# A two-layer graph network on one core: TensorE packs the adjacency words as loaded, and the gathers come three behind each piece

## The chip, the cores and the metric

The kernel runs on one core of a Trainium2 chip. The metric is the device time of one execution in microseconds; the kernel before takes 981.84 us (median of 3 runs, 980.51 to 986.42). Its engines are TensorE (PE), VectorE (DVE), ScalarE (ACT), GpSimd (POOL) and SyncE (SP), which have queues of their own and meet at semaphores. SP and POOL issue most of the DMAs.

## The reference

`x` is 8192 x 128, `adj` an 8192 x 8192 matrix in float32 in which about one entry in 4096 is 1.0 and the others are 0. Two layers follow each other, each with a residual:

```python
h = jnp.maximum(_layernorm(x, axis=-1), 0.0)
x = x + _L0_gnn_ref(h, adj, L0_gnn_weight, L0_gnn_att_weight)
h = jnp.maximum(_layernorm(x, axis=-1), 0.0)
x = x + _L1_gnn_ref(h, adj, W_msg, b_msg, W_ih, W_hh, b_ih, b_hh)

# L0: attention over the neighbours, 4 heads of 32
wh = (h @ weight).reshape(n, H, 32)
e = leaky_relu(parent[:, None, :] + child[None, :, :], 0.2)
att = softmax(where(adj[..., None] > 0, e, NEG_BIG), axis=1)
out = einsum('njh,jhf->nhf', att, wh)

# L1: a message from the sum of the neighbours, and a GRU cell
agg = adj @ h
msg = relu(agg @ W_msg.T + b_msg)
out = gru_cell(msg, h, W_ih, W_hh, b_ih, b_hh)
```

## The kernel before

The matrix has 64 tiles of 128 rows. It is read once, 268 MB in all, to find where its few entries are; a row has some two neighbours. Everything else works on short lists of neighbours. Where the lists would not hold them, a general path at the end of the program computes the result instead; it is not taken with these inputs.

**Pieces.** A tile of 128 rows is loaded as two pieces of 4096 columns (2 MB each, 128 pieces). SP loads them into the four slots of `adj_in`, one DMA per piece, and loads piece n once ScalarE is done with piece n - 4 (`ind_done`).

**A piece on its way.** ScalarE (`indicate`, L666) reads the words as int32, writes relu(1 - word) as bf16 into `ind` (three buffers), so 1 where the entry is zero, and adds up the zeros of a row into `empty`. TensorE (`pack`, L922 and L925) multiplies that with `bit_w`, a diagonal of minus powers of two, and so packs 8 columns into one number with the index of the word in the low bits: 2 matmuls of 512 columns to start a tile and 16 more for its two halves, accumulated in PSUM. VectorE (`search`, L1389) takes the eight largest of each quarter, and `decode` and `largest` make the list of up to 16 neighbours `nbr` of it.

**The step.** Four tiles are a group, 16 groups; a step of the loop is one call of `body` on each engine. It works on four groups at once: letter c scans group s, t makes the lists of group s - 1 (`list_neighbours`, `list_edges`, `edge_indices`, and the same for the second layer in `count2` to `steps2`), b computes the logits of group s - 2, g aggregates group s - 3, normalises and writes its messages to `g_table`. The order on each engine is the order written in its `body`. On ScalarE the eight `scan`s are mixed with the short work of the other groups: `spread` stands ahead of the last scan, its third copy (L694) waits for TensorE's `maxima` (L957), and that for VectorE's `row_maximum` (L1488). On TensorE the fourth pack stands behind `maxima` and `neighbours2`, and the first one behind `aggregate`. VectorE is written out the same way; `link` makes it wait for its own last instruction.

**Gathers.** GpSimd gathers with indirect DMAs of 128 rows. Per step these are `values(s - 1)`, nine gathers of single words of `adj` (L557), and then `rows(s)`, twelve gathers of rows of `wh_table` (L539), one behind the other as soon as VectorE has given the indices (`idx2_done`, `idx_done`). VectorE asks for the rows in `child_logits` (L1470) of the next step. Four steps in the second half also issue eight gathers of `g_table` (`scan_rows`). Behind the loop come four early rows (`early_rows`, L566), the twelve gathers of the last group's rows (`rows_of_last`, L548), which wait for `first_indices` (L1461), then `values(NG - 2)`, two times four early rows, `values(NG - 1)` and four early rows.

**The end.** When the last group is through, VectorE folds all checks into one flag, `over`, which all engines read. Then the message phase runs: 16 groups, for each of which GpSimd gathers rows of `g_table` (L617), TensorE sums them and applies the GRU's matrices (L1137 to L1169), ScalarE and VectorE compute the gates.

## Time and profile before

| | us |
|---|---|
| median of the runs | 981.84 |
| runs, lowest to highest | 980.51 to 986.42 |
| span of the profiled execution | 1278.8 |
| stretch from the first to the last activation of a piece (L666), profiled | 24.1 to 958.2 |

The profile is of one execution and its span is 297 us longer than the median, so durations of single instructions and the order of things can be read from it, and sums over the span have to be brought to the median. In the tables an engine counts as busy while an instruction of its own runs. A matmul's end is modelled. "Another core or an unknown queue" and "remote" mean that the profile found no increment that released the wait.

### The profile page before, as it was taken

How to read it: one execution, taken by the hardware profiler on the slowest of the kernel's cores; microseconds unless marked ns; L12 is line 12 of the kernel's file. 1: busy time of each engine (PE TensorE's matmuls, PEld its weight loads, DVE VectorE, ACT ScalarE, POOL GpSimd, SP SyncE). 2: the span in 40 equal slices, each digit the busy share in tenths (PEclk: the TensorE clock that was granted, in tenths of full speed). 3: DMA queues.
4: the chain of work that ended last, by engine and by line, in shares of the span. 5: the costliest groups of instructions: out<-in, count | busy, mean ns of one | idle time of the engine just before them, and what ended most of it. 6: DMA issues, size and time to landing. Idle time of an engine off the chain costs nothing.

```text
span 1278.8 us, 12294 instructions
## 1 busy us (share of the span) xinstructions
PE 730.5 (57%) x3331; PEld 439.4 (34%) x3381; DVE 744.5 (58%) x3128; ACT 654.5 (51%) x667; POOL 508.6 (40%) x518
## 2 busy tenths in 40 slices
PE   2665447374764747647372726363736454329987
PEld 1443224142432424324141414141414342106643
DVE  7577438484774847748472819383846451127754
ACT  2767518293774937748381809191923122005532
POOL 3110461433426234262435261727255447730360
PEclk9878767685877768777685767676767577659998
DMA  9999928685977969878684858686810002211121
GB/s 318 421 420 423 415 98 344 263 364 209 418 315 297 377 250 415 324 292 349 269 367 145 359 202 334 236 335 233 328 36 19 26 25 51 52 37 34 53 71 34
DMA packets 55750, 305.51 MB, mean 239 GB/s; under 512 B 13825, under 2 KB 31442, under 8 KB 39296
## 3 DMA queue, kind: packets, MB, share of 16 engines
q1 hardware_dynamic: 27936, 274.74, 52.9%
q0 software_dynamic: 17152, 23.15, 6.7%
q10 hardware_dynamic: 10592, 6.82, 1.8%
q8 instruction: 28, 0.46, 0.2%
q14 instruction: 42, 0.34, 0.1%
HBM read 295.65 MB, written 12.71 MB: 241 GB/s over the span
## 4 chain that ended last, share of the span: by engine, by line
another core or an unknown queue 29%; DVE 27%; PE 20%; ACT 11%; issue 8%; DMA 4%; POOL 1%; ACTq 0%; DVEq 0%; POOLq 0%
ACT ind L666 7%; PE ps L925 4%; DVE cand L1389 3%; DVE list_arena L1565 3%; DMA x<-in_x 2%; PE ps L1137 2%; PE ps L970 1%; DVE rows_in L1505 1%; PE ps L971 1%; PE ps L972 1%; PE ps L1160 1%; PE ps L904 1%; PE ps L1162 1%; PE ps L1161 1%
## 5 line engine op out<-in xcount | busy, mean ns | idle before, releaser
L666 ACT ACTIVATE ind<-adj_in 128x4096 bf16<-128x4096 int32 x128 | 461.8, 3608 | 18.1 <-PE ps L925 6.6
L925 PE MATMUL ps<-ind,bit_w 128*128 128x512 bf16 x993 | 318.2, 460 | 194.2 <-ACT ind L666 161.1
L557 POOL DMA_INDIRECT val<-in_adj,val_idx x144 | 151.7, 1054 | 421.7 <-DVE val_idx L1599 351.0
L925 PEld LDWEIGHTS ps<-ind,bit_w 128*128 128x128 bf16 x1024 | 114.5, 114 | 366.5 <-ACT ind L666 175.1
L1389 DVE MAX8 cand<-ps 128x8 f32<-128x256 f32 x256 | 91.1, 418 | 197.2 <-remote 184.3
L539 POOL DMA_INDIRECT rows_in<-wh_table,idx x180 | 180.9, 1005 | 62.3 <-issue 62.3
L617 POOL DMA_INDIRECT adj_in<-g_table,idx x96 | 93.6, 975 | 105.5 <-PE ps L1139 69.3
L694 ACT COPY pm<-ps 128x32 f32<-128x32 f32 x16 | 3.0, 185 | 233.2 <-remote 232.6
L970 PE MATMUL ps<-rows_in,ident 128*128 128x132 f32 x120 | 37.7, 412 | 59.3 <-DVE rows_in L1505 59.2
L957 PE MATMUL ps<-pm,own 128*128 128x8 f32 x128 | 24.5, 320 | 73.0 <-issue 58.9
L1719 DVE TENSOR_SCALAR adj_in<-iota,edge_row,val 128x128 f32<-128x128 f32 x128 | 34.2, 346 | 47.6 <-remote 33.8
L922 PE MATMUL ps<-idx_r,idx_w 128*128 128x512 bf16 x112 | 54.2, 484 | 10.2 <-ACT ind L666 8.3
L580 POOL DMA_DIRECT2D wh_table<-rows_in x16 | 12.2, 760 | 108.6 <-DVE rows_in L1343 108.6
L970 PEld LDWEIGHTS ps<-rows_in,ident 128*128 128x128 f32 x120 | 29.2, 299 | 71.7 <-DVE rows_in L1505 71.7
L813 ACT ACTIVATE ownT<-ps,bias_in 128x512 f32<-128x512 f32 x16 | 11.0, 687 | 83.0 <-remote 53.2
L957 PEld LDWEIGHTS ps<-pm,own 128*128 128x128 f32 x128 | 23.2, 271 | 79.9 <-issue 64.8
L1160 PE MATMUL ps<-ownT,wT 128*128 128x512 f32 x32 | 19.6, 698 | 49.3 <-ACT ownT L813 29.3
L691 ACT COPY pm<-pm 128x32 f32<-128x32 f32 x16 | 3.5, 218 | 76.8 <-issue 44.4
L1565 DVE TENSOR_TENSOR list_arena<-iota,off 128x1024 bf16<-128x1024 f32 x32 | 38.0, 1229 | 5.1 <-issue 4.5
L971 PE MATMUL ps<-rows_in,ident 128*128 128x132 f32 x120 | 34.2, 382 | 1.1 <-issue 1.1
L972 PE MATMUL ps<-rows_in,ownT 128*128 128x132 f32 x120 | 33.5, 375 | 1.0 <-issue 1.0
L944 PE MATMUL ps<-cm_rest,ownT 128*128 128x70 f32 x128 | 22.9, 337 | 18.3 <-issue 15.9
(299 smaller groups left out, 1586.2 us busy)
## 6 DMA issues: line engine op xcount, KB each, us to landing
adj_in<-in_adj SPq DMA_DIRECT2D x128, 2048.0 KB
wh_table<-rows_in POOLq DMA_DIRECT2D x16, 264.0 KB, 8.5
g_table<-t_buf ACTq DMA_DIRECT2D x16, 256.0 KB
out<-rows_in SPq DMA_DIRECT2D x16, 256.0 KB
rows_in<-wh_table,idx POOLq DMA_INDIRECT x180
val<-in_adj,val_idx POOLq DMA_INDIRECT x144
adj_in<-g_table,idx POOLq DMA_INDIRECT x112
ind<-g_table,idx POOLq DMA_INDIRECT x16
```

The costliest lines, as they stand in the source:

```text
L539: nc.gpsimd.indirect_dma_start(out=rows_in[:, s % 2, t, k, :], out_offset=None, in_=wh_table, in_offset=bass.IndirectOffsetOnAxis(ap=idx[: ...
L557: nc.gpsimd.indirect_dma_start(out=val2[:, s, k:k + 1], out_offset=None, in_=adj_values, in_offset=bass.IndirectOffsetOnAxis(ap=val_idx2[: ...
L617: nc.gpsimd.indirect_dma_start(out=edges_in[:, n % RING2, k, :], out_offset=None, in_=g_table, in_offset=bass.IndirectOffsetOnAxis(ap=idx2 ...
L666: nc.scalar.activation(ind[:, (tile * 2 + half) % IND, :], adj_in[:, slot, 0:b - a].bitcast(I32), ACT.Relu, bias=1.0, scale=-1.0, accum_ou ...
L922: nc.tensor.matmul(o, idx_w[:], idx_r[:, u * HALF:(u + 1) * HALF], start=True, stop=False)
L925: ins = nc.tensor.matmul(o, bit_w[:, b, :], ind[:, (tile * 2 + half) % IND, c0:c0 + HALF], start=False, stop=(b == BITS - 1))
L957: ins = nc.tensor.matmul(ps_pm[:, t, :], own[:, par, t, :], pm[:, t, :], start=True, stop=True)
L970: nc.tensor.matmul(o, ident[:], rows_of(s)[:, t, 0, :], start=True, stop=False)
L971: nc.tensor.matmul(o, ident[:], rows_of(s)[:, t, 1, :], start=False, stop=False)
L972: ins = nc.tensor.matmul(o, ownT[:, par, t, :], rows_of(s)[:, t, 2, :], start=False, stop=True)
L1389: ins = V.max(cand[:, t, j * 8:(j + 1) * 8], ps[:, (t % 2) * 2 + j // 2, a:b])
L1565: V.tensor_tensor(after_off[:, h], iota[:].unsqueeze(1).to_broadcast([P, 2 * G, P]), off2[:, h].rearrange("p k g -> p (k g)").unsqueeze(2) ...
```

## The change

**Slots.** `ind` is gone. The slots are five: the four of `adj_in` and the first part of a new tile `extra`, which also holds a scratch for ScalarE's output (`unread`, two buffers of bytes), the first gathered edges and later `h2T`. Piece n lies in slot (n + 2) mod 5. SP loads piece n when both TensorE and ScalarE are done with piece n - 5.

**TensorE** reads the slot itself: the upper 16 bits of each word as bf16 (every second bf16 element), 1.0 for an entry of 1.0. `bit_w` is positive now and the constant row that turned zeros into bits is gone. The matmuls are as many and as large as before. It waits for the piece's own DMA.

**ScalarE** runs the same activation for its sum only; the output, in bytes, is read by nobody. It no longer waits for TensorE.

**VectorE** marks two equal neighbours in a list (`twice`) as a further check, keeps the number found per row (`found`) and tests at the end that zeros and neighbours add up to 8192.

**GpSimd** issues `rows(s)` ahead of `values(s - 1)`, and each three gathers wait for one more piece to be counted: the rows for pieces 5, 6, 7 and 8 of step s + 1, the values for pieces 1, 2 and 3 of the step after, 21 gathers in all. For the last groups the count asked for is cut at 128, the last piece.

```diff
-SLOTS = 4
-
-
+SLOTS = 5
+SHIFT = 2
...
-        adj_in = sb("adj_in", [P, SLOTS, PIECE])
-        ind = sb("ind", [P, IND + 1, N // 2], BF16)
+        adj_in = sb("adj_in", [P, SLOTS - 1, PIECE])
+        extra = sb("extra", [P, N])
+        adj_slot = [adj_in[:, n, :] for n in range(SLOTS - 1)] + [extra[:, 0:PIECE]]
+        unread = extra[:, PIECE:PIECE + PIECE // 2].bitcast(U8).rearrange("p (b c) -> p b c", b=2)
...
+        twice = late[:, :, 0:K - 1]
         count = sb("count", [P, 3, G])
-        total = sb("total", [P, G])
+        found = sb("found", [P, T])
...
-                def load(tile, half, slot):
-                    a, b = CUT[half], CUT[half + 1]
-                    sp.dma_start(adj_in[:, slot, 0:b - a], adj[bass.ds(tile * P, P), a:b]).then_inc(adj_sem[slot], 16)
+                def load(n):
+                    a, b = CUT[n % 2], CUT[n % 2 + 1]
+                    slot = (n + SHIFT) % SLOTS
+                    sp.dma_start(adj_slot[slot], adj[bass.ds(n // 2 * P, P), a:b]).then_inc(adj_sem[slot], 16)
 
                 for c in range(0, T // XC, 2):
                     sp.dma_start(x1[:, c * XC:(c + 1) * XC, :], x_rows[:, c * XC:(c + 1) * XC, :]).then_inc(x_in[c], 16)
                 for n in range(SLOTS):
-                    load(n // 2, n % 2, n)
+                    load(n)
...
                 for n in range(SLOTS, 2 * T):
-                    sp.wait_ge(ind_done, n - SLOTS + 1)
-                    load(n // 2, n % 2, n % SLOTS)
+                    sp.wait_ge(pack_done, n - SLOTS + 1)
+                    sp.wait_ge(zeros_done, n - SLOTS + 1)
+                    load(n)
...
+                def piece(s, n):
+                    pool.wait_ge(zeros_done, min((s + 1) * 2 * G + n, 2 * T))
+
                 def rows(s):
                     if s >= 2:
                         pool.wait_ge(agg_mm, s - 1)
                     pool.wait_ge(idx_done, s + 1)
                     pool.sem_inc(passed_pool, 1)
                     for t in range(G):
+                        if s >= 1:
+                            piece(s, 5 + t)
                         for k in range(3):
...
                 def values(s):
                     pool.wait_ge(idx2_done, s + 1)
                     for k in range(E2):
+                        if s < NG - 2 and k % 3 == 0:
+                            piece(s + 1, 9 + k // 3)
...
                 for s in range(1, NG - 1):
+                    rows(s)
                     values(s - 1)
-                    rows(s)
...
-                pool.wait_ge(ind_done, 2 * T - 3)
+                pool.wait_ge(zeros_done, 2 * T - 4)
+                pool.wait_ge(pack_done, 2 * T - 4)
                 early_rows(SCAN_PRE)
-                pool.wait_ge(ind_done, 2 * T)
+                pool.wait_ge(zeros_done, 2 * T)
+                pool.wait_ge(pack_done, 2 * T)
...
-                def indicate(s, t, half):
-                    tile = s * G + t
-                    slot = (2 * t + half) % SLOTS
-                    if tile * 2 + half >= IND:
-                        act.wait_ge(pack_done, tile * 2 + half - IND + 1)
-                    act.wait_ge(adj_sem[slot], (s * 2 + (2 * t + half) // SLOTS + 1) * 16)
-                    a, b = CUT[half], CUT[half + 1]
-                    nc.scalar.activation(ind[:, (tile * 2 + half) % IND, :], adj_in[:, slot, 0:b - a].bitcast(I32), ACT.Relu, bias=1.0, scale=-1.0,
-                                         accum_out=empty[:, bass.ds(tile * 2 + half, 1)]).then_inc(ind_done, 1)
+                def count_zeros(s, t, half):
+                    n = (s * G + t) * 2 + half
+                    slot = (n + SHIFT) % SLOTS
+                    act.wait_ge(adj_sem[slot], (n // SLOTS + 1) * 16)
+                    if n >= 2:
+                        act.wait_ge(zeros_done, n - 1)
+                    nc.scalar.activation(unread[:, n % 2], adj_slot[slot].bitcast(I32), ACT.Relu, bias=1.0, scale=-1.0,
+                                         accum_out=empty[:, n:n + 1]).then_inc(zeros_done, 1)
...
+                    if q == 0:
+                        act.wait_ge(pack_done, 2 * T - 2)
...
-                        pe.wait_ge(ind_done, tile * 2 + half + 1)
+                        n = tile * 2 + half
+                        slot = (n + SHIFT) % SLOTS
+                        upper = adj_slot[slot].bitcast(BF16).rearrange("p (c two) -> p c two", two=2)[:, :, 1]
+                        pe.wait_ge(adj_sem[slot], (n // SLOTS + 1) * 16)
...
-                                ins = nc.tensor.matmul(o, bit_w[:, b, :], ind[:, (tile * 2 + half) % IND, c0:c0 + HALF],
+                                ins = nc.tensor.matmul(o, bit_w[:, b, :], upper[:, c0:c0 + HALF],
...
-                    V.tensor_scalar(bit_w[:, b, :], ident[:], -float(1 << (b + IBITS)), None, ALU.mult)
+                    V.tensor_scalar(bit_w[:, b, :], ident[:], float(1 << (b + IBITS)), None, ALU.mult)
...
+                    V.tensor_tensor(twice, nbr[:, :, 0:K - 1], nbr[:, :, 1:K], ALU.is_equal)
                     V.tensor_scalar(send[:, :, 0:KR], nbr[:, :, 2:K], float(NEI0 - 1), 0.0, ALU.subtract, ALU.max)
                     V.tensor_scalar(first2[:, :, 0], nbr[:, :, 0], float(NEI0 - 1), 0.0, ALU.subtract, ALU.max)
                     link(V.tensor_scalar(first2[:, :, 1], nbr[:, :, 1], float(NEI0 - 1), None, ALU.subtract))
-                    V.tensor_reduce(checks[:, 2, bass.ds(s, 1)], nbr[:, :, K - 1], AX.X, ALU.max)
                     V.tensor_reduce(rest[:], valid[:, par, :, 2:K], AX.X, ALU.add).then_inc(rest_done, 1)
+                    V.tensor_tensor(twice, twice, valid[:, par, :, 1:K], ALU.mult)
+                    link(V.tensor_reduce(checks[:, 2, bass.ds(s, 1)], nbr[:, :, K - 1], AX.X, ALU.max))
+                    V.tensor_reduce(checks[:, 5, s:s + 1], twice, AX.XY, ALU.max)
...
-                    V.tensor_reduce(total[:], valid[:, par], AX.X, ALU.add)
+                    V.tensor_reduce(found[:, tiles(s * G)], valid[:, par], AX.X, ALU.add)
...
+                dve.wait_ge(zeros_done, 2 * T)
+                rows_seen = unsure[:].rearrange("p q e -> p (q e)")[:, 0:T]
+                V.tensor_reduce(over[:, 6:7], empty[:], AX.X, ALU.max)
+                link(V.tensor_reduce(rows_seen, empty[:].rearrange("p (t h) -> p t h", h=2), AX.X, ALU.add))
+                link(V.tensor_tensor(rows_seen, rows_seen, found[:], ALU.add))
+                V.tensor_reduce(over[:, 7:8], rows_seen, AX.X, ALU.max)
+                V.tensor_reduce(over[:, 8:9], rows_seen, AX.X, ALU.min)
+                link(V.tensor_reduce(over[:, 0:6], checks[:], AX.X, ALU.max))
```

## Rows read from the trace of the kernel before

**Rows 1.** Page, part 1: engine, busy us (share of the span), number of instructions.

```profile
PE 730.5 (57%) x3331; PEld 439.4 (34%) x3381; DVE 744.5 (58%) x3128; ACT 654.5 (51%) x667; POOL 508.6 (40%) x518
```

**Rows 2.** Page, part 4: the chain that ended last, shares of the span by engine.

```profile
another core or an unknown queue 29%; DVE 27%; PE 20%; ACT 11%; issue 8%; DMA 4%; POOL 1%; ACTq 0%; DVEq 0%; POOLq 0%
```

**Rows 3.** Windows: stretch, its us, busy us of PE, PEld, DVE, ACT, POOL, clock, DMA share, GB/s.

```profile
162.00:181.00 19.00, 7.46 (x26) 3.87 (x26) 8.11 (x34) 0.00 (x0) 14.73 (x15) 0.68 0.32 108
...
532.34:589.86 57.52, 33.60 (x157) 19.53 (x158) 36.13 (x165) 35.63 (x31) 21.14 (x21) 0.73 0.78 311
...
647.64:716.27 68.63, 34.41 (x156) 19.95 (x158) 35.97 (x164) 34.80 (x31) 28.74 (x29) 0.65 0.67 261
...
532.34:554.50 22.16, 16.85 (x97) 9.62 (x96) 18.00 (x83) 21.09 (x19) 10.19 (x10) 0.92 1.02 423
```

**Rows 4.** Chain of waits in one step (520 to 582 us): start, us, what.

```profile
552.02 2.43 another core or an unknown queue
...
556.42 15.10 another core or an unknown queue
```

**Rows 5.** Timeline 558 to 572 us: start, us, engine, line, instruction, [idle before].

```profile
558.60 1.91 PE L925 MATMUL ps<-ind,bit_w 128*128 128x512 bf16 x4
...
562.33 0.38 PE L925 MATMUL ps<-ind,bit_w 128*128 128x512 bf16 x1 [1.05 <-issue]
...
562.46 0.99 POOL L539 DMA_INDIRECT rows_in<-wh_table,idx  x1 [0.30 <-issue]
...
571.64 0.18 ACT L694 COPY pm<-ps 128x32 f32<-128x32 f32 x1 [14.84 <-remote]
...
571.65 1.43 DVE L1389 MAX8 cand<-ps 128x8 f32<-128x256 f32 x4 [15.23 <-remote]
```

**Rows 6.** Waits: engine, line, instruction <- releaser: us in total, times, longest us.

```profile
ACT pm L694 <- remote: 232.6, 15, 26.0
...
PE ps L925 <- ACT ind L666: 161.1, 18, 23.9
```

**Rows 7.** ScalarE: the activation of a piece (by its line), and two copies.

```profile
L666 ACT ACTIVATE ind<-adj_in x128: 3599/3602/3624, 24.1 to 954.6; 128x4096 bf16<-128x4096 int32 x128
...
L666 ACT ACTIVATION_READ_ACCUMULATOR ind<-adj_in x128: 185/187/205, 27.7 to 958.1; 128x1 f32 x128
...
  PE ps L925: 6.6, 1
...
L679 ACT COPY hT<-ps 128x512 f32<-128x512 f32 x16 | 9.1, 566 | 14.6 <-PE ps L982 7.9 <-remote 6.7
...
L694 ACT COPY pm<-ps 128x32 f32<-128x32 f32 x16 | 3.0, 185 | 233.2 <-remote 232.6 <-PE ps L957 0.6
```

**Rows 8.** TensorE by lines: tiles, shapes, count | busy us, mean ns | idle before.

```profile
L925 PE MATMUL ps<-ind,bit_w 128*128 128x512 bf16 x993 | 318.2, 460 | 194.2 <-ACT ind L666 161.1 <-issue 29.8 <-DVE rows_in L1343 0.2
...
L970 PE MATMUL ps<-rows_in,ident 128*128 128x132 f32 x120 | 37.7, 412 | 59.3 <-DVE rows_in L1505 59.2
```

**Rows 9.** Timeline of VectorE in list_neighbours.

```profile
536.61 0.16 DVE L1428 TENSOR_SCALAR first<-nbr 128x4 f32<-128x4 f32 x1
...
536.68 0.16 DVE L1429 TENSOR_SCALAR first<-nbr 128x4 f32<-128x4 f32 x1
...
536.88 0.16 DVE L1430 TENSOR_REDUCE checks<-nbr 128x1 f32<-128x4 f32 x1
```

**Rows 10.** Chain of waits from 954 to 1279 us.

```profile
by line: another core or an unknown queue 42.6%; PE ps L1137 7.2%; PE ps L1160 4.4%; PE ps L1162 4.2%; PE ps L1161 4.2%; PE ps L1139 3.6%; PE ps L1148 3.2%; PE ps L1155 3.2%; issue 2.4%; PE ps L1152 2.4%; PE ps L1169 2.1%; ACT adj_in L712 1
...
954.62 3.72 ACT ind L666 x2
```

**Rows 11.** Timeline of GpSimd around the last group's first indices.

```profile
950.48 0.94 POOL L566 DMA_INDIRECT adj_in<-g_table,idx  x1 [0.30 <-issue]
...
969.94 1.00 POOL L548 DMA_INDIRECT adj_in<-wh_table,idx  x1 [18.52 <-DVE idx L1461]
```

**Rows 12.** VectorE, the read of the last group's rows: count, ns, first and last start.

```profile
L1470 DVE TENSOR_TENSOR cm<-adj_in,valid x1: 201/201/201, 1015.7 to 1015.7; 128x48 f32<-128x48 f32 x1
```

More of the change, by code:

```diff
@@ L10 @@
 I32 = mybir.dt.int32
+U8 = mybir.dt.uint8
 ALU = mybir.AluOpType
@@ L54 @@
 EARLY = SCAN_PRE + PRE
-IND = 3
 FIRST_SCAN = NG // 2 + 2
@@ L136, in gat_gru_kernel @@
         idx = sb("idx", [P, G, 3], I32)
-        checks = sb("checks", [P, 5, NG])
-        over = sb("over", [P, 14])
+        checks = sb("checks", [P, 6, NG])
+        over = sb("over", [P, 20])
         unsure = sb("unsure", [P, NG, E2])
         late = sb("late", [P, G, K])
+        twice = late[:, :, 0:K - 1]
         count = sb("count", [P, 3, G])
-        total = sb("total", [P, G])
+        found = sb("found", [P, T])
         spill = sb("spill", [P, 2, G + 2])
@@ L225, in gat_gru_kernel @@
         own2 = adj_in[:, 3, 0:4 * G * G * P // 2].rearrange("p (b h k r) -> p b h k r", b=2, h=2, k=2 * G)
-        edges_first = ind[:, IND, :].bitcast(F32).rearrange("p (b k d) -> p b k d", b=4, k=G)
+        edges_first = extra[:, PIECE + PIECE // 2:].rearrange("p (b k d) -> p b k d", b=4, k=G)
         rows_last = adj_in[:, 3, 0:3 * G * TW].rearrange("p (g k c) -> p g k c", g=G, k=3)
@@ L231, in carve @@
             return a[:, k * G * D:(k + n) * G * D].rearrange("p (b c) -> p b c", b=n)
-        h2T = ind[:].rearrange("p b c -> p (b c)").bitcast(F32).rearrange("p (q c) -> p q c", q=NG)
+        h2T = extra[:].rearrange("p (q c) -> p q c", q=NG)
         late_arena = rows_in[:].rearrange("p a g k c -> p (a g k c)")
@@ L258, in gat_gru_kernel @@
         adj_row = adj_in[:, 0:2, :].rearrange("p s c -> p (s c)")[:, 0:N]
-        all_rows = ind[:].rearrange("p b c -> p (b c)").bitcast(F32).rearrange("p (t d) -> p t d", t=T)
+        all_rows = extra[:].rearrange("p (t d) -> p t d", t=T)
         gen_max = gen[:, 0:4 * P].rearrange("p (h i) -> p h i", h=H)
@@ L723, in scan @@
                     def scan(t, half):
-                        indicate(s, t, half)
+                        count_zeros(s, t, half)
                         if isinstance(s, int) and s < 2:
@@ L1536, in count2 @@
                     link(V.tensor_scalar(late[:], nbr[:], float(NEI0 + HN), None, ALU.is_ge))
-                    V.tensor_reduce(total[:], valid[:, par], AX.X, ALU.add)
+                    V.tensor_reduce(found[:, tiles(s * G)], valid[:, par], AX.X, ALU.add)
                     link(V.tensor_reduce(count[:, 1, :], late[:], AX.X, ALU.add))
-                    V.tensor_tensor(count[:, 2, :], total[:], count[:, 1, :], ALU.subtract).then_inc(counted2, 1)
+                    V.tensor_tensor(count[:, 2, :], found[:, tiles(s * G)], count[:, 1, :], ALU.subtract).then_inc(counted2, 1)
                     V.tensor_scalar(send2[:, :, 0:K], nbr[:], float(NEI0), 0.0, ALU.subtract, ALU.max)
@@ L1683, in _ @@
                 weigh(NG - 1, (NG - 1) % 2)
-                V.tensor_reduce(over[:, 5:6], empty[:], AX.X, ALU.max)
-                link(V.tensor_reduce(over[:, 0:5], checks[:], AX.X, ALU.max))
-                for n, bound in enumerate((0.5, float(1 << IBITS), float(NEI0), P + 0.5, 0.5, PIECE + 0.5)):
-                    V.tensor_scalar(over[:, 7 + n:8 + n], over[:, n:n + 1], bound, None, ALU.is_ge)
+                dve.wait_ge(zeros_done, 2 * T)
[6 more added lines that the diff above has]
+                link(V.tensor_reduce(over[:, 0:6], checks[:], AX.X, ALU.max))
+                for n, bound in enumerate((0.5, float(1 << IBITS), float(NEI0), P + 0.5, 0.5, 0.5, PIECE + 0.5, N + 0.5)):
+                    V.tensor_scalar(over[:, 10 + n:11 + n], over[:, n:n + 1], bound, None, ALU.is_ge)
+                V.tensor_scalar(over[:, 18:19], over[:, 8:9], N - 0.5, None, ALU.is_le)
                 link(V.tensor_scalar(unsure[:], edge_row2[:], 0.5, None, ALU.is_ge))
@@ L1694, in _ @@
                 link(V.scalar_tensor_tensor(out=unsure[:], in0=val2[:], scalar=0.0, in1=unsure[:], op0=ALU.is_gt, op1=ALU.subtract))
-                link(V.tensor_reduce(over[:, 6:7], unsure[:].rearrange("p q e -> p (q e)"), AX.X, ALU.min))
-                link(V.tensor_scalar(over[:, 13:14], over[:, 6:7], -0.5, None, ALU.is_le))
-                V.tensor_reduce(over1[:], over[:, 7:14], AX.X, ALU.max).then_inc(over_done, 1)
+                link(V.tensor_reduce(over[:, 9:10], unsure[:].rearrange("p q e -> p (q e)"), AX.X, ALU.min))
+                link(V.tensor_scalar(over[:, 19:20], over[:, 9:10], -0.5, None, ALU.is_le))
+                V.tensor_reduce(over1[:], over[:, 10:20], AX.X, ALU.max).then_inc(over_done, 1)
                 dve.wait_ge(over_mm, 1)
```

6 lines of the change are left out of this document (1 added, 5 removed).

## The prediction

> **What bounds the kernel now.** I read the engine table first [rows 1]. No engine is busy for 60% of the span, so none of them alone is the bound. The chain that ended last [rows 2] says where the span went: 29%, 372 us of 1278.8, stands under "another core or an unknown queue". There is one core, so this is time in which an engine waited for an increment that the profile could not date. The rest of the chain is 1278.8 - 372 = 907 us. The median of the runs is 981.8 us, 297 us less than the profiled span, so most of the 372 us belongs to the profiled execution alone, and 981.8 - 907 = 75 us of it are left in a plain run. This is my base: sums are made on the chain and brought to the median through these 75 us.
>
> Next, one step of the loop (four tiles, eight pieces). By the windows [rows 3] a plain step takes 57.5 us and a step that also issues eight scan gathers takes 68.6 us: eight gathers more, 11.1 us more, 1.39 us each, close to POOL's spacing of 1.30 us from start to start (1.00 and 0.30, [rows 5]). In the chain of one step [rows 4] the unknown waits are 2.43 and 15.10 us, 17.5 together, so the step's own work is 57.5 - 17.5 = 40.0 us, nearly all of it DVE in program order. While POOL issues its gathers without a break, the matmuls of a pack come singly, 0.38 us and then 1.05 us of nothing, 1.43 us apart instead of 0.48 [rows 5], and ACT's third copy of `spread` and DVE's search of tile 2 get their releases together at 571.64 us, once the burst is over [rows 5]; in the whole run that copy waited 232.6 us so [rows 6]. So a burst of gathers holds TensorE's progress up. In the profiled run that costs 17.5 us a step; in a plain run at most a fifth of it is left.
>
> DMA is the other side. A step moves 311 GB/s x 57.5 us = 17.9 MB, and the loop's busy stretches move 423 GB/s at a share of 1.02 [rows 3]. A step can therefore not be shorter than 42.3 us, against 40.0 us for the chain. DVE's own work lies under DMA's by 2.3 us.
>
> **The change, part by part.**
> ScalarE. The 128 activations stay, with a byte as output instead of bf16: 3.60 us and 0.19 us for the sum before and after [rows 7]. That the width of the output doesn't matter I take from the copies: 480 more columns of four bytes cost 566 - 185 = 381 ns, 0.79 ns a column, and the bf16 activation takes 3602 / 4096 = 0.88. The bounds are 0.79 and 0.88 ns, so 3.2 to 3.6 us a piece. ACT's wait for the pack (6.6 us in all, [rows 7]) goes. Nothing of it is on the path: ACT has 8 x 3.79 = 30.3 us of a step of 42 in counts.
>
> TensorE. It packs as soon as the piece lands and not 3.8 us later. In the loop this is hidden, since the packs wait for their place in PE's program behind DVE's results; the 161 us that packs waited for ACT [rows 6] are nearly all ACT's resume after the unknown wait. At the last piece it is on the path: -3.6 us. The count of matmuls is the same (1024 and 128), and so is their size. New is the moving operand, every second bf16 of a word. No row shows such a read. Lower bound: the present 460 ns [rows 8]. Upper bound: twice the time, as the operand spans twice the bytes. I take the lower one, for the fp32 operand beside it also comes in words of four bytes, 132 columns in 412 ns [rows 8], with two records to a matmul, which is no sign of a slow read. The Trainium skill, page "SBUF — State Buffer", section on the port swizzle with its note on "cachelines", says that stepping costs nothing as long as at least two elements are taken from each 16 bytes, which holds for steps of up to 8 bf16; here the step is 2. By that rule the term is zero; no run here shows it yet.
>
> Slots. Five instead of four, but a slot is free only when both PE and ACT are done. Before, ACT alone freed it and PE could lag three pieces behind in `ind`. By the order of the step a pack ends about 4.7 us after the count of the same piece would have freed its slot, and one slot more gives 42.3 / 8 = 5.3 us. The two cancel: 0, with its own rival below.
>
> VectorE. `list_neighbours` gets two small operations and one reduction with a link: two of 0.07 to 0.10 us at the spacing of unlinked ones, 0.20 for the step over a link and 0.12 or so for the reduction itself [rows 9], 0.5 us a step. It lies under DMA's 42.3 us (40.5 against 42.3). Without that cover it is 0.5 x 16 = 8 us. The sums ahead of `over` are some six operations, 1 to 2 us, while POOL's last gathers are out.
>
> POOL in the loop. The same 21 gathers, 12 of rows and 9 of values, in threes behind pieces 5 to 8 and then 1 to 3 of the next step. Rows are asked for by DVE four pieces later, about 20 us, so their landing stays hidden. What may go is the holding up of PE. Of the 75 us left in a plain run I give the loop its part of the unknown waits: the part behind the last count holds 42.6% of 325 us, 138 us [rows 10], the loop 234 of 372, so 47 us. In the window from 162 to 181 us ACT counts nothing [rows 3]; it lies in the third step, so 13 steps follow. In these DMA's bound takes 2.3 us each, 30 us, which no order of gathers gives back. 47 - 30 = 17 us can go. Bounds: 0 and 47.
>
> POOL at the end. Here the pacing costs. Before, POOL had finished its rows, values and early rows at 951.4 us and sat idle for 18.5 us until the first indices of the last group, 969.9 us [rows 11]. Now the last three gathers of rows come after the last count (958.3 us, [rows 10]), and the nine values and four early rows behind them: 16 x 1.30 = 20.8 us, to 979.1 us, so the last group's rows start 9.2 us later. DVE asks for them at 1015.7 us [rows 12], less some 22 us of unknown waits on the way [rows 10], about 994; they would land at 979.1 + 12 x 1.30 + 2 = 997. POOL then has values, early rows, values and early rows again before the message rows, which all engines wait for. I take +8 us, bounds 0 and 17 (all thirteen gathers).
>
> Sum: 981.8 - 17 (loop) - 3.6 (last pack) + 8 (POOL's end) = 969.2 us.
>
> **The rivals.**
> A. Faster by the sum above: the loop comes down to DMA's rate. For it: 1.39 us per gather in the step, and DMA's share of only 0.78 in a plain one [rows 3]. Against it: most of that is the profiled execution's own. 938 to 972 us; 969 is the sum. Chance 0.45.
> B. The loop is at DMA's bound already, and the 47 us are refills and short waits that no pacing touches. Then only the end counts: 981.8 - 3.6 + 8 = 986 us. Chance 0.32, 972 to 992 us, the lower part where a few us of the loop go.
> C. On the slower side: slots hang on PE's program. The last pack of a step stands behind `maxima`, which needs DVE's row maximum; the slots of its two pieces are then freed late. It decides as soon as a pack ends more than a piece (5.3 us) and the spare of the ring later than even spacing asks; 2 us of idle DMA a step are 13 x 2 = 26 us, with the end 981.8 + 26 + 4 = 1012 us. Chance 0.16, from 993 to 1020 us.
> D. The stepped read costs. At twice the time, the 64 pack matmuls that read a piece take 64 x 0.24 = 15.4 us more of a step at 2.4 GHz (half the 0.48 us of the slow stretch in [rows 5]). Even if only a third of it reaches the path it is 5.1 x 13 = 66 us: 1048 us. The rule of the skill named above speaks against it. Chance 0.07.
>
> **How the numbers follow.** The prediction is A's 969 us. Its own range is 938 to 972 us. The range for all reaches from 938 (all 47 us of the loop go, with little lost at the end) to 1006, which takes in B and the nearer part of C; left out are D, C's far part and what may lie under 938, 0.18 together. A measurement of this kernel tells about 1% from no change. Faster by over 1% (under 972): 0.45. Within 1% (972 to 992): 0.32. Slower by over 1%: C and D, 0.23.
>
> **What the profile of the changed kernel would show.** For A: gathers in threes with gaps between them, unknown waits in a step well under 17.5 us, DMA's share in the loop over 0.78, a plain step under 57.5 us, and no new wait of SP for packs. For B: the same share of DMA in its busy stretches and a shorter profiled span, but the same median. For C: DMA's share falls while SP waits for PE's pack. For D: the pack matmul's mean over 460 ns at the same clock. At the end: some 20 gathers without a break behind the last count, and the last group's rows from about 9 us later, counted from the last count. ACT's piece at 3.6 us and DVE's step 0.5 us longer test the small terms. The prediction is wrong by its main step if the unknown waits shrink and the median does not, for then they were never in a plain run.

## The result and the profile after

The changed kernel takes 982.94 us (median of 20 runs, 979.84 to 992.92) where the kernel before took 976.97 us beside it (median of 20, 969.72 to 986.42). The ratio is 1.0064 (95%: 1.0043 to 1.0084): slower by 0.6%, less than the 1% that counts here as a move, but clear of zero, and on the other side of where the prediction put it (969 us). The prediction also started from the 981.84 us of its three runs; over 20 runs the same kernel stands at 977. Medians and ratios leave out executions far above the others of their kernel: of the 130 of the kernel before on record 1277.25, 1052.64 and 1001.68 us, of e1 1068.08 and of e8 982.00.

Page of the changed kernel, span 983.5 us: part 1 (as [rows 1]), from part 2 the DMA row (busy tenths in 40 slices of 24.6 us), and part 4's shares by engine (as [rows 2]).

```profile
PE 700.1 (71%) x3381; PEld 439.5 (45%) x3381; DVE 757.2 (77%) x3181; ACT 658.7 (67%) x667; POOL 524.9 (53%) x518
...
DMA  9999976999999999999999999999992111233332
...
PE 34%; DMA 29%; DVE 10%; issue 10%; ACT 9%; POOL 6%; ACTq 0%; POOLq 0%; DVEq 0%; SPq 0%
```

The span fell from 1278.8 to 983.5 us and "another core or an unknown queue" is gone from the chain, while the time of the runs rose. Busy times are nearly those of [rows 1]: 757.2 us on DVE where there were 744.5, 658.7 on ACT where there were 654.5. The two profiles therefore do not compare two kernels; they compare an unusual execution with an ordinary one. The kernel before, profiled once more (experiment `e5_before_again`), shows what an ordinary one is: span 970.4 us, the run's time 972.23. Its page, part 1 and the shares of part 4:

```profile
PE 687.1 (71%) x3331; PEld 428.6 (44%) x3381; DVE 750.4 (77%) x3128; ACT 658.1 (68%) x667; POOL 528.1 (54%) x518
...
DMA 41%; PE 22%; ACT 15%; DVE 9%; issue 7%; POOL 5%; ACTq 0%; POOLq 0%; DVEq 0%
```

From here on "before" means this second profile. The loop, from 300 to 700 us, in the columns of [rows 3]; before, then after:

```profile
300.00:700.00 400.00, 283.13 (x1383) 174.07 (x1409) 326.53 (x1460) 317.38 (x269) 226.80 (x214) 0.81 1.00 404
```

```profile
300.00:700.00 400.00, 287.23 (x1425) 180.45 (x1423) 332.95 (x1494) 317.50 (x267) 221.00 (x213) 0.80 1.00 403
```

DMA is busy all of the time in both, at 404 and 403 GB/s. Nothing was there to be won by spreading gathers. The pacing itself did what it says, as POOL's waits in the changed kernel show (total us, times, longest):

```profile
POOL val L567 <- ACT extra L677: 69.3, 30, 5.3
```

The loss is behind the loop. GpSimd's timeline in the changed kernel, then in the version with the old gathers (`e2_pack_alone`). Columns: start, us, instruction, [idle before]. L567/L563 are `values`, L583/L579 the scan gathers, L547 `rows(14)`, L576 the early rows, L556/L554 the last group's rows, L629/L625 the first gather of the message phase.

```profile
725.13 1.00 POOL L567 DMA_INDIRECT val<-in_adj,val_idx  x1 [1.61 <-ACT extra L677]
...
729.03 0.96 POOL L583 DMA_INDIRECT edges_more<-g_table,idx  x1 [0.30 <-issue]
...
753.78 1.00 POOL L547 DMA_INDIRECT rows_in<-wh_table,idx  x1 [1.71 <-ACT extra L677]
...
757.69 1.00 POOL L567 DMA_INDIRECT val<-in_adj,val_idx  x1 [0.30 <-issue]
...
775.80 1.02 POOL L556 DMA_INDIRECT adj_in<-wh_table,idx  x1 [0.30 <-issue]
...
831.81 0.94 POOL L576 DMA_INDIRECT adj_in<-g_table,idx  x1 [0.30 <-DVE over_i L1724]
838.35 0.94 POOL L629 DMA_INDIRECT adj_in<-g_table,idx  x1 [5.60 <-DMA g_table<-t_buf]
```

```profile
711.40 0.96 POOL L579 DMA_INDIRECT edges_more<-g_table,idx  x1 [0.30 <-issue]
...
728.77 1.16 POOL L563 DMA_INDIRECT val<-in_adj,val_idx  x1 [7.28 <-DVE val_idx L1612]
...
763.25 1.00 POOL L554 DMA_INDIRECT adj_in<-wh_table,idx  x1 [1.78 <-DVE idx L1474]
...
827.30 0.94 POOL L625 DMA_INDIRECT adj_in<-g_table,idx  x1 [5.60 <-DMA g_table<-t_buf]
```

With the old order GpSimd has run out of work by 721 us and waits 7.28 us for DVE's indices; the last group's rows start when DVE has them. With the paced order the same eight scan gathers begin at 729.03 and not at 711.40 us, behind `values(12)`, which wait for counts (the last time 1.61 us); later it issues without a break from 753.78 to 832.75 us, 58 gathers, and the last group's rows start behind the queue. VectorE had their indices ready 11.4 us before:

```profile
764.27 0.17 DVE L1478 CAST idx<-first 128x8 int32<-128x8 f32 x1
```

The chain of waits of the changed kernel behind the last count (start, us, what) is GpSimd's queue up to the landing of the last values:

```profile
749.30 3.72 ACT extra L677 x2
760.29 1.00 POOL val L567
...
775.80 1.02 POOL adj_in L556
...
825.40 1.00 POOL val L567
826.70 2.32 DMA val<-in_adj,val_idx
```

From the landing of the last values the rest is the same in both kernels: VectorE's flag, the last group's messages, their write to `g_table` and then the first message gather, 9.3 us behind that landing (829.02 to 838.35 us, and 817.97 to 827.30 in e2).

Two marks measure this in every kernel below: L, where ScalarE reads the sum of its last count (0.2 us before the count's end), and M, the start of the first message gather. From M to the end of the span all take 145 to 146.4 us, but for e7 (147.6) and e11 (158.0). Each mark is from one profiled execution: L alone lies between 747.3 and 754.4 us in kernels whose loops turn out alike, so its 3.3 us in the table tell nothing, and the 10.2 us of M - L are what is followed up.

| kernel | us (median) | ratio to before | L | M | M - L |
|---|---|---|---|---|---|
| before, again | 973.73 | 0.9969 (0.9922 to 1.0016) | 749.5 | 824.9 | 75.4 |
| after | 982.94 | 1.0064 (1.0043 to 1.0084) | 752.8 | 838.4 | 85.6 |

### The profile page after: what moved, and what is told of

Same layout as the page of the kernel before. It is cut to its first block, busy times and chain, and to the rows that moved or that the text cites. A ratio compares the mean times of both kernels' runs of the same rounds, so it can differ in the third digit from the quotient of the medians.

```text
span 983.5 us, 12536 instructions
## 1 busy us (share of the span) xinstructions
PE 700.1 (71%) x3381; PEld 439.5 (45%) x3381; DVE 757.2 (77%) x3181; ACT 658.7 (67%) x667; POOL 524.9 (53%) x518
## 4 chain that ended last, share of the span: by engine, by line
PE 34%; DMA 29%; DVE 10%; issue 10%; ACT 9%; POOL 6%; ACTq 0%; POOLq 0%; DVEq 0%; SPq 0%
DMA adj_in<-in_adj 16%; PE ps L941 11%; DMA extra<-in_adj 8%; ACT extra L677 6%; DMA x<-in_x 3%; PE ps L1153 3%; POOL val L567 2%; PE ps L1004 2%; PE ps L960 2%; PE ps L917 2%; DVE cand L1403 2%; PE ps L938 2%; PE ps L1155 1%; PE ps L1177 1%; PE ps L1176 1%
## 5 line engine op out<-in xcount | busy, mean ns | idle before, releaser
L677 ACT ACTIVATE extra<-adj_in 128x4096 uint8<-128x4096 int32 x102 | 368.4, 3612 | 63.1 <-DMA adj_in<-in_adj 62.3
L547 POOL DMA_INDIRECT rows_in<-wh_table,idx x180 | 192.8, 1071 | 165.2 <-issue 133.6
L941 PE MATMUL ps<-adj_in,bit_w 128*128 128x512 bf16 x816 | 234.9, 431 | 1.0 <-DMA adj_in<-in_adj 0.9
L567 POOL DMA_INDIRECT val<-in_adj,val_idx x144 | 146.9, 1020 | 110.5 <-ACT extra L677 69.3
L941 PEld LDWEIGHTS ps<-adj_in,bit_w 128*128 128x128 bf16 x816 | 87.0, 107 | 122.3 <-issue 44.0
L629 POOL DMA_INDIRECT adj_in<-g_table,idx x96 | 98.7, 1029 | 34.5 <-issue 28.6
L677 ACT ACTIVATE extra<-extra 128x4096 uint8<-128x4096 int32 x26 | 93.9, 3610 | 14.1 <-DMA extra<-in_adj 14.0
L941 PE MATMUL ps<-extra,bit_w 128*128 128x512 bf16 x208 | 60.8, 429 | 0.0
L1004 PE MATMUL ps<-wT,hT 128*128 128x128 f32 x128 | 30.4, 412 | 29.6 <-ACT hT L690 29.6
L1004 PEld LDWEIGHTS ps<-wT,hT 128*128 128x128 f32 x128 | 26.0, 302 | 31.3 <-ACT hT L690 31.3
L960 PEld LDWEIGHTS ps<-cm_rest,ownT 128*128 128x128 f32 x128 | 28.3, 323 | 20.7 <-DVE cm_rest L1490 20.2
L941 PEld LDWEIGHTS ps<-extra,bit_w 128*128 128x128 bf16 x208 | 22.1, 106 | 30.8 <-issue 10.9
```

Source lines behind the costliest of these rows:

```text
L547: nc.gpsimd.indirect_dma_start(out=rows_in[:, s % 2, t, k, :], out_offset=None, in_=wh_table, in_offset=bass.IndirectOffsetOnAxis(ap=idx[: ...
L567: nc.gpsimd.indirect_dma_start(out=val2[:, s, k:k + 1], out_offset=None, in_=adj_values, in_offset=bass.IndirectOffsetOnAxis(ap=val_idx2[: ...
L629: nc.gpsimd.indirect_dma_start(out=edges_in[:, n % RING2, k, :], out_offset=None, in_=g_table, in_offset=bass.IndirectOffsetOnAxis(ap=idx2 ...
L677: nc.scalar.activation(unread[:, n % 2], adj_slot[slot].bitcast(I32), ACT.Relu, bias=1.0, scale=-1.0, accum_out=empty[:, n:n + 1]).then_in ...
L941: ins = nc.tensor.matmul(o, bit_w[:, b, :], upper[:, c0:c0 + HALF], start=False, stop=(b == BITS - 1))
L960: ins = nc.tensor.matmul(ps_c[:, t].rearrange("p k c -> p (k c)"), ownT[:, par, t, :], cm_rest[:, t].rearrange("p k c -> p (k c)"), start= ...
```

## The experiments

Each ratio is to runs of the kernel before on the same chip, with its 95% interval. The kernels of a call share those runs; across calls only ratios should be compared. The times of the kernel before fall into two heaps: of the 127 executions used, 64 lie between 969 and 976 us and 41 between 979 and 983. Its median in a call (973.7 to 979.0 us) depends on how many fell into each, and a ratio leans by a few tenths of a per cent with it: `e5_before_again`, the same kernel word for word, comes out at 0.9969. Its profiled execution (972.23 us) is of the lower heap; no profile shows what the upper one does differently.

**The two halves of the change.** `e1_pacing_alone` is the kernel before with the new order and waits of the gathers (on `ind_done`); `e2_pack_alone` is the changed kernel with the old ones.

```diff
# e1, onto before (order rows(s), values(s - 1) too)
+                        if s >= 1:
+                            piece(s, 5 + t)
+                        if s < NG - 2 and k % 3 == 0:
+                            piece(s + 1, 9 + k // 3)
# e2, onto after: these four lines out
-                    rows(s)
-                    values(s - 1)
+                    values(s - 1)
+                    rows(s)
```

> The kernel before with the changed order and pacing of the gathers alone (the piece they wait for is ScalarE's ind_done); TensorE still packs from ind, four slots. Theory 1 (the loop is at DMA's rate whatever the gathers do, and the pacing costs at the end because it pushes 13 gathers, 17 us of GpSimd, behind the last piece): 8 to 17 us slower, ratio 1.008 to 1.017, and a profiled span near the median with GpSimd busy without a break for over 50 gathers behind the last activation. Theory 2 (the pacing is neutral and the five slots that hang on TensorE cost it): ratio 1.000. Theory 3 (my forecast's: pacing relieves the loop by 17 us, the end costs 8): ratio 0.99.

> The changed kernel with the order and the timing of the gathers of the kernel before: values, then rows, as soon as their indices are there. Theory 1: the pack's part is neutral in the loop and gives the 3.7 us of the last piece: ratio 0.994 to 0.998 to the kernel before, and the profiled span is far over the median again, with unknown waits of 15 us and more a step. Theory 2: 1.006, as slow as the whole change. Theory 3: over 1.00, since the relief of the loop is missing.

Measured: e1 987.17 us, 1.0104 (1.0040 to 1.0168, five runs), L 747.3, M - L 84.7. e2 974.81 us, 0.9975 (0.9943 to 1.0007), L 749.9, M - L 77.4. So the pacing carries the whole loss and the pack part none of it; if anything the pack part gains a quarter of a per cent, which isn't clear of zero. Both halves leave L where it was. Against its expectation e2's profile has no unknown waits and a span of 973.4 us, though its gathers come in the old bursts: the first sign that the profile of the kernel before was the unusual thing. All its twelve runs lie between 971.8 and 977.5 us, the changed kernel's twenty between 979.8 and 992.9, so this pair shows the loss without the two heaps. No run takes the waits and the new order of rows and values apart; "pacing" stands for both.

**Where in the pacing.** `e3_end_unpaced` takes the waits and the new order away from the last groups only (`rows(14)`, `values(13)`); `e4_loop_pacing_alone` does the same to e1.

```diff
-                        if s >= 1:
+                        if 1 <= s < NG - 2:
...
-                        if s < NG - 2 and k % 3 == 0:
+                        if s < NG - 3 and k % 3 == 0:
...
-                    rows(s)
-                    values(s - 1)
+                    if s == NG - 2:
+                        values(s - 1)
+                    rows(s)
+                    if s < NG - 2:
+                        values(s - 1)
```

> The changed kernel, but values(13) and rows(14) go as in the kernel before, values first and unpaced; all other steps are paced. Theory 1: the 6 to 10 us at the end come back and the 3.7 us of the earlier pack show: ratio 0.993 to 0.998. Theory 2: 1.006, nothing comes back, for the loss is in the loop. Theory 3: 0.98.

> The kernel before with pacing in the loop only, the last groups' values(13) and rows(14) unpaced and in the old order. It tells what pacing does to the loop by itself. Theory 1 and theory 2: ratio 1.000 within 0.003. Theory 3: 0.98. By every theory its profile shows the loop of the kernel before without the unknown waits of the bursts, and I expect DMA's share at 1.0 in it and steps of 43 to 46 us.

Measured: e3 982.59 us, 1.0050 (1.0022 to 1.0078), M - L 85.1; e4 983.62 us, 1.0071 (1.0032 to 1.0110), M - L 83.1. Neither gets the loss back. By these two alone it could have been the pacing inside the loop. GpSimd's timeline of e3 shows why it wasn't: `values(13)` still start late.

```profile
736.61 1.01 POOL L567 DMA_INDIRECT val<-in_adj,val_idx  x1 [0.30 <-issue]
...
769.97 2.19 POOL L556 DMA_INDIRECT adj_in<-wh_table,idx  x1 [0.31 <-issue]
```

At 736.61 us, with 0.30 us of idle before them, against 728.77 us in e2 with 7.28 us of idle: `values(12)`, still paced, and the eight scan gathers behind them had already filled the queue. With values first, `rows(14)` then come last in that full queue, and VectorE waits 5.7 us for them ahead of its last lists. `e10_pacing_to_step_11` therefore ends the pacing at `rows(11)` and `values(10)`.

```diff
-                        if s >= 1:
+                        if 1 <= s < NG - 4:
...
-                        if s < NG - 2 and k % 3 == 0:
+                        if s < NG - 5 and k % 3 == 0:
...
-                    rows(s)
-                    values(s - 1)
+                    if s >= NG - 4:
+                        values(s - 1)
+                    rows(s)
+                    if s < NG - 4:
+                        values(s - 1)
```

> The whole change, but order and pacing end with rows(11) and values(10); from values(11) on, the gathers go as before, values first and at once. If the loss of the pacing lies in what it defers to the last steps, where GpSimd has no idle time left, this kernel is as fast as the pack alone: 0.996 to 0.999, and from the last activation to the first gather of the message rows it takes 77 us as there and not 85. If pacing costs in the loop as well, it stays near 1.005.

Measured: 973.83 us, 0.9986 (0.9957 to 1.0015), L 748.6, M 824.98, M - L 76.4. Its timeline has the idle back:

```profile
727.16 1.15 POOL L567 DMA_INDIRECT val<-in_adj,val_idx  x1 [5.41 <-DVE val_idx L1619]
...
761.67 1.00 POOL L556 DMA_INDIRECT adj_in<-wh_table,idx  x1 [1.52 <-DVE idx L1481]
```

That places the loss, by M - L of one profile each and by the times (0.9986 against 1.0064, in different calls): pacing up to `rows(11)` and `values(10)` costs nothing and brings nothing, and the pacing behind it costs what the change lost, 85.6 - 76.4 = 9.2 us of M - L.

**Was the premise true?** `e5_before_again` is the kernel before, word for word.

> The kernel before, word for word, profiled a second time. If bursts of gathers hold TensorE up in a profiled execution, its span is again near 1279 us with unknown waits of 15 us and more a step. The kernel with the pack alone has the same bursts and a profiled span of 973 us, so I rather expect that the first profile was of a disturbed execution: a span near 977 us, DMA's share at 1.0 in the loop and the last activation of a piece ending at 747 to 755 us.

Measured: span 970.4 us (against 1278.8), no unknown waits; median 973.73 us. The twelve row gathers come in the same burst as in [rows 5], from 559.44 to 573.87 us, and TensorE in the same stretch (start, us, instruction):

```profile
559.17 4.00 PE L925 MATMUL ps<-ind,bit_w 128*128 128x512 bf16 x11
...
564.53 1.03 PE L925 MATMUL ps<-ind,bit_w 128*128 128x512 bf16 x4
...
567.85 1.90 PE L925 MATMUL ps<-ind,bit_w 128*128 128x512 bf16 x8 [1.22 <-ACT ind L666]
```

Eleven matmuls in 4.00 us are 0.36 us each, eight in 1.90 us are 0.24, in the middle of the burst; in [rows 5] they came 1.43 us apart. A burst does not hold up TensorE in an ordinary execution. One of the 33 plain runs of the kernel before in this call took 1277.25 us, so executions of that length occur, and rarely. That it is the same kind as the one first profiled isn't shown: its granted clock is recorded as 1.0 of full speed, the profiled one's as 0.746.

**How DMA-bound is the loop?** `e9_more_dve` puts nine of one comparison of `count2` where there was one, each waiting for the one before, in every step of e2.

```diff
-                    link(V.tensor_scalar(late[:], nbr[:], float(NEI0 + HN), None, ALU.is_ge))
+                    for _ in range(9):
+                        link(V.tensor_scalar(late[:], nbr[:], float(NEI0 + HN), None, ALU.is_ge))
```

> The pack alone, with VectorE's comparison that fills late in count2 done nine times in place of once, each linked: some 8 x 0.24 = 1.9 us more of VectorE in every step, in line with its other work. If the loop is at DMA's rate, the 13 steps behind the start hide nearly all of it and only what repeats behind the last piece can show (1.9 us): ratio to the kernel before 0.997 to 1.001. If VectorE's order sets the step, 25 us and more: over 1.02.

The window from 300 to 700 us in e2 and in e9:

```profile
300.00:700.00 400.00, 282.99 (x1423) 177.74 (x1421) 330.81 (x1494) 318.45 (x270) 224.45 (x214) 0.80 1.00 402
...
300.00:700.00 400.00, 283.71 (x1427) 177.01 (x1425) 348.58 (x1570) 319.13 (x271) 229.20 (x215) 0.81 1.00 403
```

Measured: 972.99 us, 0.9978 (0.9949 to 1.0006), the same as e2's 0.9975. DVE's busy time in the window rises from e2's 330.81 to 348.58 us, 17.8 us over nine steps or 2.0 us a step, and DMA moves 403 GB/s where e2 has 402. So VectorE has at least 2.0 us of slack a step, and the 0.5 us that the change gave it is free.

**When the pack starts.** `e6_pack_behind_count` lets TensorE wait for ScalarE's count of the piece, as before, and not for its DMA.

```diff
-                        pe.wait_ge(adj_sem[slot], (n // SLOTS + 1) * 16)
+                        pe.wait_ge(zeros_done, n + 1)
```

> The pack alone, but TensorE waits for ScalarE's count of the piece (zeros_done) and not for the piece's DMA, as in the kernel before. If the loop is at DMA's rate, only the last piece shows it: TensorE 3.6 us later there, and 0 to 3.7 us of it in the time, since GpSimd's gathers set the end: ratio to the kernel before 0.998 to 1.001, where the pack alone had 0.9975. If the early pack relieves the loop, over 1.005.

Measured: 974.55 us, 0.9974 (0.9936 to 1.0012), M - L 77.0 against e2's 77.4. Packing at the piece's landing is worth nothing, at the last piece too, and the rows say why. TensorE's last pack and VectorE's search of it, in e2, then in e6; below them the search in the kernel before:

```profile
748.81 1.97 PE L937 MATMUL ps<-extra,bit_w 128*128 128x512 bf16 x8
...
754.86 1.43 DVE L1399 MAX8 cand<-ps 128x8 f32<-128x256 f32 x4
```

```profile
748.16 1.98 PE L937 MATMUL ps<-extra,bit_w 128*128 128x512 bf16 x8 [1.80 <-ACT extra L673]
...
752.36 1.43 DVE L1399 MAX8 cand<-ps 128x8 f32<-128x256 f32 x4
```

```profile
753.32 1.42 DVE L1389 MAX8 cand<-ps 128x8 f32<-128x256 f32 x4 [1.72 <-PE ps L925]
```

Counted from L, e2's last pack starts 1.1 us before and e6's 0.3 us behind, so the lead is 1.4 us and not 3.8: TensorE still had the piece before to pack. And VectorE begins the search 5.0 us behind L in e2 and 4.5 in e6, in both without idle time, for it is busy with the lists of the other tiles. In the kernel before it had waited 1.72 us for the pack, which is all that a sooner pack could have given.

**The fifth slot.** `e7_four_slots` gives e2 four slots, each still freed by both engines.

```diff
-SLOTS = 5
-SHIFT = 2
+SLOTS = 4
+SHIFT = 0
...
-        adj_in = sb("adj_in", [P, SLOTS - 1, PIECE])
-        adj_slot = [adj_in[:, n, :] for n in range(SLOTS - 1)] + [extra[:, 0:PIECE]]
+        adj_in = sb("adj_in", [P, SLOTS, PIECE])
+        adj_slot = [adj_in[:, n, :] for n in range(1, SLOTS)] + [extra[:, 0:PIECE]]
```

> The pack alone with four slots in place of five, each freed by TensorE and ScalarE both. It asks what the fifth slot is worth. If slots that hang on TensorE's program were a danger with five, four must show it clearly: DMA's share in the loop under 0.97 and 10 us and more. If the ring has spare room, the ratio stays within 0.003 of the pack alone's 0.9975. I expect 1.005 to 1.02: a slot less takes 5.5 us of a spare of some 5 to 9.

The same window in e7:

```profile
300.00:700.00 400.00, 280.83 (x1389) 177.38 (x1415) 327.98 (x1489) 317.03 (x270) 224.25 (x213) 0.79 1.00 399
```

Measured: 981.89 us, 1.0045 (1.0011 to 1.0080), L 755.6 against 749.9, M - L 76.8. With four slots tied to TensorE L comes 5.7 us later, the loop moves 399 GB/s for 402, and the time is 0.7% above e2's. DMA's share still reads 1.00, where under 0.97 was expected. The fifth slot pays for the tie to TensorE; that it brings more than that no run shows.

**A better end.** In e2's end GpSimd issues `values(14)`, eight early rows, `values(15)`, four early rows. The chain to `over` needs the values, the early rows are needed only afterwards. `e8_values_sooner` sends `values(15)` ahead of the last eight; `e12_before_values_sooner` makes the same move in the kernel before. `e11_early_rows_later` goes on from e8 and puts the last eight early rows into the message phase, just ahead of the rows of their groups.

```diff
# e8 onto e2, and e12 onto before
                 values(NG - 2)
                 early_rows(SCAN_PRE + 1)
-                early_rows(SCAN_PRE + 2)
                 values(NG - 1)
+                early_rows(SCAN_PRE + 2)
# e11 onto e8, with the wait for these rows moved along
-                early_rows(SCAN_PRE + 2)
-                early_rows(SCAN_PRE + 3)
...
+                        if q in (SCAN_PRE + 2, SCAN_PRE + 3):
+                            early_rows(q)
                         message_rows_of(q, 0)
```

> The pack alone with the old gathers, and at the end values(15) ahead of the early rows of group 10 (order: values 14, early rows 9, values 15, early rows 10, early rows 11). In the pack alone the indices of values(15) are there at 798.9 us and its first gather starts at 804.7, and the flag that all engines wait for hangs on its last. If GpSimd's queue sets the end, the flag comes 5 us earlier and the kernel takes 5 us less: ratio 0.990 to 0.994 to the kernel before. If the end is set elsewhere, it stays at 0.9975.

> The kernel with values(15) sooner (0.9917), and the early rows of groups 10 and 11 issued in the message phase, just ahead of those groups' other rows. There the first gather of the message rows started at 826.5 us, right behind these eight, while the last rows of g_table had been written some 4 us before. If GpSimd's queue sets the start of the message phase, 4 us are gained: 0.986 to 0.990. If the message phase then waits for the eight gathers, nothing: 0.992.

> The kernel before with one change: at the end values(15) is issued ahead of the early rows of group 10, as in the kernel with the pack where this took the ratio from 0.9975 to 0.9917. If GpSimd's queue sets the end there as well, 3 to 6 us less: 0.993 to 0.997. If the gain needs the pack's earlier last tile, 1.000.

Measured:

| kernel | us | ratio to before | L | M | M - L |
|---|---|---|---|---|---|
| e8 | 969.84 | 0.9917 (0.9876 to 0.9958) | 752.6 | 826.5 | 73.9 |
| e11 | 985.96 | 1.0131 (1.0074 to 1.0187) | 751.7 | 825.4 | 73.7 |
| e12 | 974.00 | 0.9983 (0.9942 to 1.0025) | 750.1 | 819.6 | 69.5 |

e8 beats both kernels by measurement: 0.8% under before, in the call in which the kernel before had its highest median (979.0 us); against 976.0, the median of all its 127 executions, it would be 0.6%. Against e2 (0.9975, 0.9943 to 1.0007) the intervals overlap; against e6, which has e2's gathers and ran in the same call, e8 is 4.7 us lower. M - L falls by 3.5 us of the 10 that the eight early rows take, since `values(15)` then wait for VectorE's indices:

```profile
802.61 2.29 POOL L563 DMA_INDIRECT val<-in_adj,val_idx  x1 [1.43 <-DVE val_idx L1612]
```

The same move on the kernel before, e12, is not clear of nothing, though M - L of its profile fell by 5.9 us. So e8 is the best version found, and how much of its gain is the move isn't settled. e11 was a miss: M - L is 73.7 us (73.9 in e8), and the message phase takes 158 us for 146. Waits of TensorE and ScalarE in e11 (total us, times, longest):

```profile
PE ps L1149 <- DMA adj_in<-g_table,idx: 10.2, 4, 3.9
...
ACT ownT L822 <- PE ps L1151: 41.9, 16, 7.3
```

and in e8, where TensorE waits so once, for 2.9 us:

```profile
ACT ownT L822 <- PE ps L1151: 30.8, 16, 4.2
```

So the eight gathers cost nothing ahead of M, where they lay beside the chain to `over` (without them M - L doesn't fall), and in the message phase they push back rows that TensorE waits for: 8 x 1.25 = 10 us of queue against the 11.6 us that the phase lost. The medians lie 16.1 us apart, in different calls; the rest isn't explained.

**The stepped read**, as the rows of three profiles show it: the kernel before, e2, after (TensorE's pack by lines; columns as in [rows 8]).

```profile
L925 PE MATMUL ps<-ind,bit_w 128*128 128x512 bf16 x993 | 297.9, 440 | 58.9 <-ACT ind L666 55.5 <-issue 1.3 <-DVE rows_in L1343 0.2
```

```profile
L937 PE MATMUL ps<-adj_in,bit_w 128*128 128x512 bf16 x816 | 230.7, 426 | 0.6 <-DMA adj_in<-in_adj 0.6
```

```profile
L941 PE MATMUL ps<-adj_in,bit_w 128*128 128x512 bf16 x816 | 234.9, 431 | 1.0 <-DMA adj_in<-in_adj 0.9
```

440 ns before at a granted clock of 0.846 of full speed, 426 and 431 ns with the stepped operand at 0.831 and 0.825. It costs nothing here. By the rule in the Trainium skill, page "SBUF — State Buffer", section on the port swizzle (note on cachelines), a step of 2 in bf16 is free, and the traces agree: 426 and 431 ns against 440. ScalarE's activation with the byte output, and with bf16:

```profile
L677 ACT ACTIVATE extra<-adj_in x102: 3599/3617/3629, 23.9 to 743.5; 128x4096 uint8<-128x4096 int32 x102
```

```profile
L666 ACT ACTIVATE ind<-adj_in x128: 3599/3617/3622, 23.9 to 746.0; 128x4096 bf16<-128x4096 int32 x128
```

3617 ns both ways: the width of the output doesn't matter here.

## Why the prediction was wrong

**The step that failed** is the premise, "981.8 - 907 = 75 us of it are left in a plain run", of which 47 us were given to the loop and 17 us to the change. The 907 us took the chain outside the unknown waits of a disturbed execution for the chain of an ordinary one. But when an ordinary execution isn't held up, other waits stand in the chain: in `e5_before_again` 41% of it is DMA, where [rows 2] had 4%. Unknown waits are not 75 us there but none, while the bursts are the same. The loop had 0 us to give, not 17, as e10 shows, where its pacing changes nothing (973.83 us, e2 974.81). This was the lower bound of that term, and the prediction's last part had named the sign of it: unknown waits shrink and the median does not. A span 297 us above the median of the runs should have been read as a warning against any sum made on that chain.

**The rate of DMA.** The bound of a step was put at 42.3 us from 423 GB/s, the best stretch of [rows 3]. Over 400 us an ordinary loop moves 404 GB/s, so a step is 17.9 MB / 404 GB/s = 44.3 us. Over 13 steps that takes 13 x 2.0 = 26 us more, and 47 - 30 - 26 is below zero: with this rate alone the gain of 17 us would have been none. The number was there to be doubted: the stretch was one of 22 us in an execution where DMA stood idle for much of each step.

**The last pack, -3.6 us: nothing.** The term took the pack for the end of the path. VectorE comes to that search 5.0 us behind L without having waited for it, in the kernel before after 1.72 us of waiting, so 1.7 us was the most to be had; e6 finds none of it (M - L 77.0 against 77.4).

**GpSimd's end, +8 us: right in size and in the main in mechanism.** M - L rose by 8.2 us from e2 to after, and the medians of these two stand 982.94 - 974.81 = 8.1 us apart, in different calls. The last group's rows start 775.80 - 752.8 = 23.0 us behind L, in e2 763.25 - 749.9 = 13.4: 9.6 us later, where 9.2 was forecast, and behind the sixteen gathers that it named (753.78 to 775.80 us). But the place was drawn too narrowly. The 18.5 us of idle that it was reckoned against [rows 11] are 1.78 us in e2, since an ordinary loop leaves GpSimd less time, and the delay begins further ahead than `values(13)`, in the two steps that e10 frees and e3 doesn't. That the two sizes agree so closely owes something to luck.

**Slots 0, VectorE's 0.5 us 0, stepped operand 0, byte output 0:** all four right, by e7, e9 and the rows above. The first was a narrow one: four slots instead of five would have cost 0.7%.

**The rivals.** It is B: the loop at DMA's rate, only the end counts. Its 986 us hold the same -3.6 us; without them the sum is 981.8 + 8 = 990, and on the 20-run median 977 + 8 = 985, against 982.9. The rest, some 2 us, has the size and the sign of e2's 0.25%, which is itself not clear of zero. A fell with its premise. C's tie of slots to TensorE is real but covered by the fifth slot, and D did not occur.

**What would have been the right sum:** loop 0 (DMA share 1.00), last pack 0, GpSimd's end +8, so 985 us, slower by 0.8%.

What stays open: what holds TensorE to one matmul in 1.4 us in a disturbed execution, and whether pacing the gathers would help there. The changed kernel was not seen in one, and they can't be called up. Open too is how much of the loss is the waits and how much the new order, and what parts the two heaps of the kernel before.

## What to carry to other kernels

Hold the span of a profile against the times of the plain runs before anything else; if it is far off, take from it the durations of single instructions and the order of things, and no waits. Where DMA's share is 1.00, as here, look for no gain from savings of the engines inside the loop (those tried here brought none), and judge a change to it by what it leaves in the queues when the loop ends. Work that is deferred in an in-order queue comes back at the place where the queue has no idle left, which can be several steps before the end; and the order there should follow what the chain needs first (`values(15)` ahead of early rows), without moving work into a phase that waits for the same queue.

## What was unexpected of the hardware

One of the 130 plain executions of the kernel before took 1277.25 us, and the one first profiled was as long (span 1278.8 us), with TensorE's matmuls 1.43 us apart while GpSimd issued gathers; in the second profile of that kernel they ran 0.24 to 0.36 us apart under the same gathers. The cause isn't settled.

The kernel's DMA moved 402 to 404 GB/s for 400 us on end (399 with four slots), with three engines and a queue of gathers beside it, and eight extra linked operations of DVE a step changed neither that nor the time.
